# Two-layer gated cross-attention with ternary and product-key FFN: transposes of key and expert weights moved ahead of the gate product, attention 1 issued tile 0 first, table load and copies moved, products of ones added between TensorE's waits

**Profiler page.** One profiled execution on the slowest core, in us unless ns is written; L12 is line 12 of the kernel. 1 busy time (PEld: TensorE's weight loads), 2 busy tenths in 40 slices (PEclk: granted clock), 3 DMA queues, 4 the chain that ended last, 5 costly groups with the idle time before them and its releaser, 6 DMA issues.

```text
span 91.8 us, 1801 instructions; the slowest of 8 cores (81.9 to 91.8 us)
## 1 busy us (share of the span) xinstructions
PE 74.7 (81%) x464; PEld 59.8 (65%) x464; DVE 62.3 (68%) x279; ACT 41.6 (45%) x79; POOL 24.2 (26%) x43
## 2 busy tenths in 40 slices
PE   2879999857999899984764780699999999599980
PEld 3679778743998899833512330466987785699880
DVE  1553268888793065335469997981899989999841
ACT  0532256962223911485187899834518376000000
POOL 5338000320000002100048999990007300000000
PEclk9999999996555555699999999859999999999999
DMA  0777999900000000000000000000000000001000
GB/s 3 196 205 225 215 221 346 245 12 0 0 0 4 0 0 0 0 0 11 0 0 0 4 0 4 0 0 0 0 7 0 0 0 0 0 0 32 0 7 29
DMA packets 5408, 4.05 MB, mean 44 GB/s; under 512 B 277, under 2 KB 5014, under 8 KB 5398
## 3 DMA queue, kind: packets, MB, share of 16 engines
q1 hardware_dynamic: 5110, 3.80, 15.4%
q10 hardware_dynamic: 288, 0.13, 0.5%
HBM read 3.80 MB, written 0.13 MB: 43 GB/s over the span
## 4 chain that ended last, share of the span: by engine, by line
PE 66%; issue 9%; DVE 9%; ACT 7%; DMA 4%; POOL 1%; ACTq 1%; DVEq 1%; POOLq 0%
PE summed L698 9%; PE work L490 7%; PE work L698 7%; PE ring L714 4%; PE work L733 4%; DMA w_in<-in_L_xattn_WQ 4%; PE ring L683 3%; PE ring L686 3%; DVE weight L1344 3%; PE ring L498 2%; PE summed L480 2%; PE summed L404 2%; PE summed L521 1%; PE work L683 1%; PE work L448 1%
## 5 line engine op out<-in xcount | busy, mean ns | idle before, releaser
L367 POOL TENSOR_TENSOR weight<-sim 128x1024 f32<-128x1024 f32 x6 | 11.3, 1914 | 7.7 <-DVE weight L1344 7.7
L1344 DVE SCALAR_TENSOR_TENSOR weight<-weight,theta 128x1024 f32<-128x1024 f32 (+1 forms) x11 | 12.4, 1181 | 0.1
L783 ACT ACTIVATE weight<-ring 128x1024 f32<-128x1024 f32 x8 | 8.2, 1024 | 2.7 <-PE ring L686 2.7
L698 PEld LDWEIGHTS summed<-ident,weight 128*128 128x128 f32 x64 | 8.2, 152 | 1.4 <-issue 0.4
L698 PE MATMUL summed<-ident,weight 128*128 128x128 f32 x64 | 9.0, 291 | 0.0
L698 PE MATMUL work<-ident,weight 128*128 128x128 f32 x64 | 7.6, 274 | 1.2 <-DVE weight L1344 1.2
L490 PEld LDWEIGHTS work<-keysT,wqT 128*128 128x128 f32 x32 | 7.5, 332 | 1.2 <-issue 1.1
L698 PEld LDWEIGHTS work<-ident,weight 128*128 128x128 f32 x64 | 7.0, 141 | 1.9 <-issue 1.8
L683 PE MATMUL ring<-pick_hm,splitT 128*128 128x512 bf16 x16 | 4.8, 378 | 4.1 <-DVE weight L1344 3.4
L490 PE MATMUL work<-keysT,wqT 128*128 128x32 f32 x32 | 7.3, 386 | 0.4 <-ACT wqT L783 0.4
L318 POOL TENSOR_TENSOR rstd<-var_eps,mhalf 128x1 f32<-128x1 f32 x2 | 1.2, 604 | 18.9 <-DVE var_eps L1060 18.9
(11 more groups left out here) (217 smaller groups left out, 170.2 us busy)
## 6 DMA issues: line engine op xcount, KB each, us to landing
wq_in<-in_L_ffn_wq SPq DMA_DIRECT2D x2, 512.0 KB, 8.7
down_in<-in_L_ffn_expert_down SPq DMA_DIRECT2D x1, 512.0 KB, 10.4
up<-in_L_ffn_expert_up SPq DMA_DIRECT2D x1, 512.0 KB, 11.2
ffn_in<-in_L_ffn_w_gate SPq DMA_DIRECT2D x1, 256.0 KB, 5.7
ffn_in<-in_L_ffn_w_up SPq DMA_DIRECT2D x1, 256.0 KB, 6.0
ffn_in<-in_L_ffn_w_down SPq DMA_DIRECT2D x1, 256.0 KB, 5.0
keys_in<-in_L_ffn_keys SPq DMA_DIRECT2D x1, 256.0 KB, 5.9
xin<-in_x SPq DMA_DIRECT2D x1, 128.0 KB, 2.7
```

Source lines behind the costliest of these rows:

```text
L367: tt(weight[:, u, :].rearrange("p (i j) -> p i j", j=NK), half[:, 0, :].unsqueeze(2).broadcast_to([P, NK, NK]), half[:, 1, :].unsqueeze(1) ...
L698: last = mm(sums[t][:, c, :], weight[:, u, c * P:(c + 1) * P], ident[:], start=(first and c % 4 == 0), stop=(final and c % 4 == 3), is_tra ...
L783: cp = lambda o, i: nc.scalar.activation(o, i, ACT.Copy)
L1344: stt(w[:, part], source[:, part], theta[:, t, h:h + 1], w[:, part], ALU.is_ge, ALU.mult).then_inc(selected, 1)
```

**Starting point.**

- median time (2 runs): 93.71 us (93.63 to 93.78)
- profiled execution, its own time: 93.41 us
- its span, slowest core (core 2): 91.8 us
- spans of cores 0 to 7: 86.9, 86.5, 91.8, 85.6, 91.4, 83.0, 81.9, 85.0 us
- busy on core 2: TensorE, VectorE, ScalarE, GpSimd: 74.7, 62.3, 41.6, 24.2 us
- chain that ended last: PE, issue, DVE, ACT, DMA: 66%, 9%, 9%, 7%, 4%

**Computes.**

```python
# per core: x and ctx are 256 tokens x 128
x = x + tanh(g_xattn[0]) * xattn0(layernorm(x), ctx, ctx, WK, WV, WQ)      # causal softmax attention
x = x + tanh(g_ffn[0])   * bitlinear_ffn(layernorm(x), w_gate, w_up, w_down)
#   bitlinear: 8-bit rounded activations x ternary weights;  silu(gate) * up, then down (inner 512)
x = x + tanh(g_xattn[1]) * xattn1(layernorm(x), ctx, Wq, Wkv)              # softmax attention, no mask
x = x + tanh(g_ffn[1])   * product_keys(layernorm(x), norm_w, wq, keys, expert_down, expert_up)
#   sim = (x_norm @ wq) . keys: 8 heads x 2 halves x 32 keys; top 16 of each half,
#   top 16 of the 1024 sums of a head, then
#   out = sum over the chosen of gelu(x_norm . down[e]) * relu(score) * up[e]
```

**Patch.** TensorE: both halves of the query weights are turned ahead of the gate product (the second half into `ring[1]`, so that `summed` is free for the expert weights), the expert weights are turned before and right behind the gate and up products, the order of `fold_keys`, `turn_ternary` and `turn_hidden` changes, and in attention 1 tile 0 goes through its transposes, its output and its similarities before tile 1's output. ScalarE: the copies follow that order, and the Exp table is loaded ahead of the first copy of the hidden values. VectorE: it takes over the copy of `w_sim`, and the second tile's residual and the statistics behind it go in between the searches of the first tile. GpSimd: the candidates of tile 0 come ahead of the last normalisation. The numbers of `keep_warm` products change, and new groups of them stand between waits from attention 1 to the first selections.

```diff
--- before.py
+++ after.py
@@ -35,7 +35,7 @@
 SELECTS = (2, 3, 4, 5, 6, 7, 0, 1) + tuple(range(8, 16))
 
 
-WARM_START = 20
+WARM_START = 22
 WARM_WEIGHTS = 6
 
 
@@ -376,13 +376,12 @@
             rstd_of(1)
             for t in range(T):
                 rstd_of_tile(t)
+            candidates(0)
+            tail_candidates(0)
             rstd_of(3)
             norm_offset()
 
             gate_scale()
-
-            candidates(0)
-            tail_candidates(0)
             pairs(0)
             pairs(1)
             pool.wait_ge(sim_ready, SIM_PARTS[1][0])
@@ -474,10 +473,10 @@
                     last = turn(to[:, c * P:(c + 1) * P], ffn_in[:, i, c * P:(c + 1) * P], ident[:])
                 last.then_inc(tern_turned, 1)
 
-            def turn_wq(j):
+            def turn_wq(j, to):
                 pe.wait_ge(wq_landed[j], 16)
                 for i in range(EC):
-                    last = turn(summed[:, i, :], wq_in[:, (EC * j + i) * P:(EC * j + i + 1) * P], ident[:])
+                    last = turn(to[:, i * P:(i + 1) * P], wq_in[:, (EC * j + i) * P:(EC * j + i + 1) * P], ident[:])
                 last.then_inc(wq_turned, 1)
 
             def fold_keys(j):
@@ -527,21 +526,22 @@
             pe.wait_ge(pool_const, 11)
             pe.wait_ge(wk0_in, 16)
             turn(bank[0][:, 0:P], w_in[:, 0, :], ident[:])
+            keep_warm(4, spare_sum)
             pe.wait_ge(wq0_in, 16)
             turn(bank[0][:, P:2 * P], w_in[:, 1, :], ident[:]).then_inc(w_turned, 1)
             pe.wait_ge(ctx_in, 16)
             for t in range(T):
                 last = turn(bank[1][:, t * P:(t + 1) * P], cin[:, t, :], ident[:])
             last.then_inc(ctx_turned, 1)
-            keep_warm(4, spare_sum)
+            keep_warm(6, spare_sum)
             fold(0)
-            keep_warm(6, spare_sum)
+            keep_warm(8, spare_sum)
             turn_xhat()
             pe.wait_ge(ctxT_ready, 1)
             pe.wait_ge(v0_in, 16)
             values(0, w_v0[:])
             project(0)
-            keep_warm(6, spare_sum)
+            keep_warm(9, spare_sum)
             for q in range(T):
                 scores(q)
 
@@ -576,32 +576,35 @@
             last.then_inc(keys_turned, 1)
             pe.wait_ge(v_ready, 2)
             keep_warm(6, spare_value)
-            turn_wq(0)
+            turn_wq(0, flat(summed[:]))
+            pe.wait_ge(w_qk_ready, 2)
+            turn_wq(1, ring[1][:])
             pe.wait_ge(abs_summed, 3)
-            pe.wait_ge(w_qk_ready, 2)
-            mm(ring[1][:, 2:3], ones[:], w_abs[:, 2:3], start=True, stop=True).then_inc(abs_mm, 1)
-            keep_warm(4, spare_value)
+            pe.wait_ge(ternT_ready, 2)
+            mm(ring[0][:, 0:1], ones[:], w_abs[:, 2:3], start=True, stop=True).then_inc(abs_mm, 1)
 
             pe.wait_ge(hq_rounded, T)
             for t in range(T):
                 last = turn(bank[0][:, t * P:(t + 1) * P], xhat[:, t, :], ident[:])
             last.then_inc(hq_turned, 1)
-            pe.wait_ge(w_qk_ready, 2)
-            keep_warm(4, spare_value)
+            pe.wait_ge(wqT_ready, 1)
+            turn_down(0)
+            pe.wait_ge(keysT_ready, 1)
+            keep_warm(5, bank[1][:, 0:P])
             pe.wait_ge(hqT_ready, 1)
             pe.wait_ge(w_mean_ready, 2)
-            for t in range(T):
-                gate_and_up(t)
-
-            pe.wait_ge(keysT_ready, 1)
-            for j in range(3):
+            gate_and_up(0)
+            pe.wait_ge(wqT_ready, 2)
+            gate_and_up(1)
+
+            turn_down(1)
+            fold_keys(0)
+            fold_keys(1)
+            turn_ternary(bank[1], 2)
+            fold_keys(2)
+            turn_hidden(0)
+            for j in range(3, 6):
                 fold_keys(j)
-            turn_ternary(bank[1], 2)
-            fold_keys(3)
-            turn_wq(1)
-            turn_hidden(0)
-            fold_keys(4)
-            fold_keys(5)
             pe.wait_ge(ternT_ready, 3)
             contract(0)
             turn_hidden(1)
@@ -612,25 +615,24 @@
             fold_keys(7)
             scores_tile(0)
             turn_xs(0, 1)
-            turn_down(0)
-            project_tile(1)
-            turn_down(1)
-            scores_tile(1)
             pe.wait_ge(w_folded_ready, 1)
             mm(ring[1][:, 512:512 + SIMW], centre[:], w_folded[:], start=True, stop=True).then_inc(w_sim_mm, 1)
+            project_tile(1)
             pe.wait_ge(downT_ready, 2)
             turn_probs(1, 0)
+            scores_tile(1)
             attend(1, 0)
+            turn_xs(1, 0)
             turn_probs(1, 1)
-            attend(1, 1)
-
-            turn_xs(1, 0)
             pe.wait_ge(w_sim_ready, 1)
+            keep_warm(5, bank[0][:, 384:512])
             pe.wait_ge(xsT_ready, T + 1)
             for j in range(2):
                 mm(first_sim[:, j], xsT[:, 1, 0:P], w_sim[:, j * SIMW // 2:(j + 1) * SIMW // 2], start=True,
                    stop=True).then_inc(sim_mm, 1)
+            attend(1, 1)
             turn_xs(1, 1)
+            keep_warm(7, spare_value)
             pe.wait_ge(xsT_ready, T + 2)
             mm(second_sim, xsT[:, 1, P:2 * P], w_sim[:], start=True, stop=True).then_inc(sim_mm, 1)
 
@@ -736,12 +738,15 @@
 
 
             less(0, sim_hm[:, 0, :, 0, :], sim_hi_ready, rest_mm)
+            keep_warm(13, spare_value)
             less(0, sim_hm[:, 0, :, 1, :], mid_ready, low_mm)
             less(1, sim_hm[:, 1, :, 0, :], sim_hi_ready, rest_mm)
+            keep_warm(9, spare_value)
             turn_split(0, flat(summed[:]))
             less(1, sim_hm[:, 1, :, 1, :], mid_ready, low_mm)
             pe.wait_ge(pick_const, 3)
             pe.wait_ge(up_in, 16)
+            keep_warm(10, ring[0][:, 0:P])
 
             pairs(2)
             pairs(3)
@@ -749,6 +754,7 @@
             turn_split(1, flat(summed[:]))
             pairs(4)
             pe.wait_ge(splitT_ready, 3)
+            keep_warm(24, spare_sum)
             pairs(5)
             sum_head(2)
             pairs(6)
@@ -841,10 +847,10 @@
                 nc.scalar.activation(ffn_ternT[:, i, :], ps, ACT.Identity,
                                      bias=minus_round[:, 0:1]).then_inc(ternT_ready, 1)
 
-            def turned_wq(j):
+            def turned_wq(j, ps):
 
                 act.wait_ge(wq_turned, j + 1)
-                cp(flat(wqT[:, EC * j:EC * (j + 1), :]), flat(summed[:])).then_inc(wqT_ready, 1)
+                cp(flat(wqT[:, EC * j:EC * (j + 1), :]), ps).then_inc(wqT_ready, 1)
 
             def silu_of(t):
                 act.wait_ge(gate_mm, t + 1)
@@ -875,35 +881,35 @@
             load_table(ACT.Silu)
             act.wait_ge(keys_turned, 1)
             cp(keysT[:].rearrange("p a q d -> p (a q d)"), bank[1]).then_inc(keysT_ready, 1)
-            turned_wq(0)
-
-
+            turned_wq(0, flat(summed[:]))
+            turned_wq(1, ring[1][:])
+
+            def turned_down(j):
+
+                act.wait_ge(down_turned, j + 1)
+                cp(downT[:, j * 512:(j + 1) * 512], flat(summed[:, 4 * j:4 * j + 4, :])).then_inc(downT_ready, 1)
+
+            turned_down(0)
             act.wait_ge(adeq_ready, 2)
             for t in range(T):
                 silu_of(t)
+            turned_down(1)
             ternary(2, bank[1])
-            turned_wq(1)
+            load_table(ACT.Exp)
             act.wait_ge(hh_turned, 1)
             nc.scalar.activation(flat(hhT[:, 0]), ring[0][:, 0:512], ACT.Identity,
                                  bias=minus_round[:, 0:1]).then_inc(hhT_ready, 1)
-            load_table(ACT.Exp)
             turned_xs(0, 0)
             project_tile(0)
-            turned_xs(0, 1)
             act.wait_ge(keys_folded, EC)
             nc.scalar.activation(w_folded[:], bank[0], ACT.Copy, scale=norm_col[:, 0:1]).then_inc(w_folded_ready, 1)
+            turned_xs(0, 1)
+            exponential(1, 0)
             project_tile(1)
-            exponential(1, 0)
-            for j in range(2):
-                act.wait_ge(down_turned, j + 1)
-                cp(downT[:, j * 512:(j + 1) * 512], flat(summed[:, 4 * j:4 * j + 4, :])).then_inc(downT_ready, 1)
+            turned_probs(1, 0)
             exponential(1, 1)
-            turned_probs(1, 0)
+            turned_xs(1, 0)
             turned_probs(1, 1)
-            act.wait_ge(w_sim_mm, 1)
-            cp(w_sim[:], ring[1][:, 512:512 + SIMW]).then_inc(w_sim_ready, 1)
-            for t in range(T):
-                turned_xs(1, t)
 
 
             def in_psum(t):
@@ -978,6 +984,7 @@
 
             scores_of(0)
             high_of(0)
+            turned_xs(1, 1)
             scores_of(1)
             mid_of(0)
             high_of(1)
@@ -1099,7 +1106,7 @@
 
                 dve.wait_ge(abs_mm, part + 1)
                 cols = (slice(0, 2), slice(2, 3))[part]
-                tsc(w_mean[:, cols], (ring[1][:, 0:2], ring[1][:, 2:3])[part], 1.0 / (INNER * D), 1e-5, ALU.mult,
```

(16 more changed lines are left out.)

**Effect.** The edit saved 7.6% of the run time.

| | before | after |
|---|---|---|
| median time | 93.74 us (92.70 to 94.07, 10 runs) | 87.08 us (85.91 to 88.61, 11 runs) |
| ratio after / before | | 0.924, 95% interval 0.915 to 0.933 |
| profiled execution, its own time | 93.41 us | 87.72 us |
| its slowest span | 91.8 us (core 2) | 86.2 us (core 1) |
| its fastest span | 81.9 us | 82.5 us |

What follows compares the result with a forecast made beforehand. Bound: TensorE's ordered stream, by each core's clock. Two cases weighed about evenly, 89.3 us (91.8 - 4.2 + 1.7) and 84.2 us (span 85.0 - 2.5 = 82.5), allowing for partial falls: 87.0 us, range 83.8 to 91.0.

Steps and rivals of the forecast that it cites:

- The step that the clock decides: Ahead of the gate product: moved turnings fill TensorE's idle time, so the clock lost about 21 us in may be kept.
- The price that it put on the low clock: Slowest core, FFN and key folding at clock 0.50: about 10 us, against about 3 us for a fall in attention 1.
- The two cases weighed: Clock still falling at 21 us, time 89.3 us, or kept until attention 1, 84.2 us; weighed about evenly.
- the clock still falls at 21 us: Slowest core, span 91.8 - 4.2 = 87.6 us, with 1.7 us outside it a time of 89.3 us.
- The good case: Clock kept until attention 1: slowest core like the one of 85.0 us, span 85.0 - 2.5 = 82.5, time 84.2 us.
- the core of 85.0 us: Core before the change whose clock fell only in attention 1 and the similarities; its span ended at 85.0 us.
- The terms of the order: Work taken off TensorE's chain up to the first similarities: 4.2 us at the low clock, some 2.5 at the full one.
- second turning of query weights 2.0: Slow core's chain: turning (1.77 us) and its copy (1.03 us) taken off, of which 2.0 us counted.
- expert weights 1.2: Slow core's chain: one turning (0.85 us) taken off, about as much again spread over the other half, together 1.2 us.
- The 4.2 us: Total taken off the slow core's chain at the low clock: query weights, expert weights and the second tile's output product.
- The products cost next to nothing: Added products of ones fill other waits of TensorE and cost next to nothing while a wait stands behind them.
- The way to the slower side: Emptier attention 1 drops the clock into the selections, added products delay work: 5 us and more back, 94.5 us; slower 0.07.

**Why the prediction was right in its sum and wrong in its steps.**

**Main cause.** The change is faster because the slowest cores no longer drop to half TensorE clock at 21 us and stay there for 17 us. The kernel before waited ahead of the gate product (0.9, 0.2 and 0.7 us on core 2, the slowest; in the lines, the start in us, the time, and in brackets the idle time before and what ended it):

```profile
19.30 0.35 PE L582 MATMUL ring<-w_abs,ones 128*128 128x1 f32 x2 [0.89 <-DVE w_abs L1095]
20.12 0.41 PE L587 MATMUL work<-ident,xhat 128*128 128x128 f32 x2 [0.22 <-DVE xhat L1170]
21.42 1.87 PE L498 MATMUL ring<-ffn_ternT,hqT 128*128 128x512 bf16 x4 [0.67 <-DVE hqT L1179]
```

Three of its eight cores fell there (at 20 to 21 us), and two of the three stayed down for 17 us and set the time. The old order with nothing but 22 more products of ones in just those waits took 87.53 us against 93.11, a ratio of 0.936 (0.927 to 0.945); the whole change has 0.924 (0.915 to 0.933). The change fills most of the same waits with turnings of query and expert weights that it moves there (the keys are turned where they were). Its new order, with all added products of ones taken out, took 87.95 us against 94.10. So order and products are two ways to the same gain, and they do not add. The other executions agree. Cores 2 and 4, down from 21 to 38 us, have a mean clock of 0.888. Of 14 more executions of the kernel before, timed beside the experiments, 12 have a core at 0.886 to 0.890 and took 91.66 to 94.65 us; the one whose lowest core is at 0.904 took 90.40 us, and the one with no core below 0.940 took 88.34 us. No core of the changed kernel is below 0.936 in any of 12 executions.

**The account of the slowest core.** Its span went from 91.8 to 86.2 us, 5.6 less. Durations at full clock come from cores that held it: 16.78 us (old order) and 15.14 us (new order) from the first gate product to the first similarity product, 45.35 and 45.77 us from there to the end.

| term | from | us |
|---|---|---|
| clock, gate product to similarities | (23.31 - 16.78) - (18.28 - 15.14) | -3.4 |
| clock, similarities to end | (47.07 - 45.35) - (45.77 - 45.77) | -1.7 |
| order, gate product to similarities | 15.14 - 16.78 | -1.6 |
| order, similarities to end | 45.77 - 45.35 | +0.4 |
| start of the gate product | 22.15 - 21.42 | +0.7 |
| sum | | -5.6 |

The clock is 5.1 us of it, the order 1.2. The last line is no effect of the change: the slowest core of after got its first query weights 0.8 us later (its second turning starts at 5.98 us, not at 5.17).

**The step that the clock decides, right.** The prediction read two kinds of cores from the trace of before, one that lost its clock at 21 us and ended at 91.8 us, and ones that kept it until attention 1 and ended at 82 to 85, and said that the moved turnings fill the wait in between. No core of the changed kernel is below 0.95 from 20 to 25 us. The price that it put on the low clock, about 10 us for the slowest core against the fastest, holds more than that: the low clock from 21 to 38 us is 6.5 us of it (23.31 - 16.78), a later fall at 58 to 62 us 1.7, and a gate product that starts later 1.5 (at 21.42 us, not at 19.95).

The Trainium skill, page "TensorE: Matmul & The Clock Gate", section "What's actually happening", says of the two levels that the low one is the default and that activity releases it; the runs agree, in that products whose results nothing reads hold the level and take 6.4% off the time. In the new order with the added products of ones taken out, all eight cores were at 1.00 from 20 to 25 us, with the moved transposes and 8 products of ones fewer ahead of the gate product than before. The same page of the Trainium skill says in "Part 4: PE-mode transpose" that the full clock doesn't engage for transposes. Here 8 transposes of query weights took 1.04 us ahead of the gate product at a clock of 1.00 and 1.95 us at 0.50 on the slow core of before, so for these transposes the measurement decides against that.

**The two cases weighed, wrong.** The prediction took the mean of two cases: the clock still falls at 21 us (89.3 us), or it is kept until attention 1 (84.2 us). What happened is neither. The clock held at 21 us and fell at 24.5 to 27.7 us, on every core of the profile, for 7 to 10 us. In front of it stands a wait that the change itself made: with the second turning of the query weights moved ahead, nothing stands ahead of the turning of the first hidden tile, and TensorE idles 1.36 us for VectorE. With 24 products of ones put there, all eight cores of the profile stayed at 1.000 and the kernel took 84.93 us. So the wait cost the change about 2.2 us of median time (87.08 - 84.93; the two were timed apart, beside 93.74 and 94.10 us of the kernel before). The wait doesn't always end the full clock: in three profiles that have it, of the changed kernel and of two with products of ones taken out, 23 of 24 cores fell and one kept 1.00 through the same 1.36 us.

That the forecast of 87.0 us met the measured 87.08 is therefore luck: it is the mean of two cases of which neither came. The good case set a span of 82.5 us, and the slowest core took 86.2. The fall that came cost as much as the one that this case held at another place (3.1 and 3.0 us). The order brought 1.2 us and not 2.5. And the gate product of this core began 2.3 us later than on the core of 85.0 us that the case was built on (at 22.15 us, not at 19.85), a difference between cores that no term held. The good case's 84.2 us is near the 84.93 with the wait filled by luck too, since no fall of 3 us is left there.

**The terms of the order, mis-sized.** The prediction counted 2.5 us at full clock for shorter work on the chain (second turning of query weights 2.0 and expert weights 1.2 at half clock, second tile's output 1.0). At full clock it measured 1.64 us up to the similarities, of which 0.42 us is given back behind them: the second tile's residual and the statistics now stand on VectorE in between the searches of the first tile, which the chain runs through (read from the chain, not tested alone). Net 1.2 us. Which of the moved pieces bring the 1.64 us was not tested apart. At full clock the second turning of the query weights had not been on the chain at all. The chain of waits of core 6 of the kernel before, which held the clock there, goes through VectorE's multiply and maximum of the hidden tiles:

```profile
21.07 0.70 DVE hh L1195
21.87 0.70 DVE amax L1200
...
23.66 0.68 DVE hh L1195
...
26.47 0.63 PE ring L505 x4
```

No turning of query weights is between these lines, where the slow core's chain had one of 1.77 us. Here the chain read on a slow core overrated what TensorE's work is worth on the others. The 4.2 us for a core at half clock throughout the stage was not tested, since no core of the changed kernel was.

**The products cost next to nothing, right.** From the first similarity product to the end it takes 45.69 to 45.80 us with and without the four added groups of 13, 9, 10 and 24 products around the first selections, on cores that held the clock there. Without them four cores of eight fell at 45 to 50 us, for 0.8 to 0.9 us each.

**The way to the slower side** (an emptier attention 1 in which the clock falls into the selections) did not happen: from 40 to 80 us every core is at 1.00.

What stays open: why the low clock lasted 17 us on cores 2 and 4 of before, 3 to 4 us on its cores 1 and 3 and 7 to 10 us on the changed kernel's, with TensorE recorded busy almost throughout in all of these; and why, behind the same waits, one core falls and another does not.

**What to carry to other kernels.**

Read the granted clock of every core by stages before the chain of waits. If the slowest cores differ from the fastest by a stretch at half clock, first find the waits of TensorE just ahead of its start, and price the work by a core that held the clock. When work is moved into a wait, look at the wait that it leaves behind: here it took back about 2.2 of the 8.8 us that could be had (93.7 to 84.9), and 24 products of ones recovered it.

**What the runs showed of the hardware that was not expected.**

- A wait of TensorE of 1.35 to 1.39 us, with shorter ones before it, went with the loss of the full clock 24 to 29 us in on 23 of 24 cores in three profiles, and filling that one wait kept all eight cores of a fourth at 1.000. One core had the wait of 1.36 us and kept 1.00.
- Once low, the clock did not come back quickly with work: core 2 of before was at 0.50 from 22 to 38 us, with TensorE recorded busy for 4.90 and 4.69 us of the two stretches of 5 us from 25 to 35, core 1 of after from 28 to 36 us with 2.00 us of each 2.
- The eight cores run the same program but fall at different places, core 1 of before not at 21 us though its waits there (0.90, 0.22 and 0.67 us) are those of cores 2 and 4: at about 20, 21, 29, 30, 36, 43 and 44 us in one execution of the kernel before.
